# Layer 0 of a four-layer graph network: the norm, its row store and the own products are begun inside the edge search, and five of seven looks lead the additions

## The chip, the cores and the metric

One core of one Trainium2 chip. The metric is the device time of one execution in microseconds (us), lower is better. Engines are named as in the profile: PE is TensorE (matmuls; PEld its weight loads), DVE is VectorE, ACT is ScalarE, POOL is GpSimd, SP is SyncE, which here only issues DMAs. A "q" behind a name (SPq, DVEq) is the engine's instruction queue.

## What is computed

Four message-passing layers on a graph of 6,250 nodes with 256 features and 106,250 edges, each layer normalised ahead and added to its input. Only layer 0 is touched:

```python
h = jnp.maximum(_layernorm(x, axis=-1), 0.0)
# _L0_gnn_ref(h, edge_index, W, b), with edge_index = (src, dst):
#   dst, src = edge_index[0], edge_index[1]
#   agg = zeros_like(h).at[dst].set(h[src])     # the last edge written to a node wins
#   return concatenate((h, agg), axis=-1) @ W.T + b
x = x + _L0_gnn_ref(h, edge_index, L0_gnn_W, L0_gnn_b)
```

So for each node the kernel must find the last edge whose first index is that node, gather that edge's other row of h, and add h times one half of W, the gathered row times the other half, and the bias. The first product is called the own product here, the gathered rows the last rows. Layers 1 to 3 (relational, attention, plain sums, all by gathers of edge rows) are the same before and after.

## The kernel before

x stands in SBUF as X, 49 tiles of 128 nodes (50 with padding), and a second array Hh of the same size holds h. A third one, R0, is scratch in layer 0. Layer 0 is the function last_edges, one block in which each engine has its own straight list of instructions, tied by semaphores. What an engine does next is fixed by the order in which its list was written, and nothing is planned at run time.

**The search.** DVE makes one-hot matrices in 28 steps of 30 chunks (one_hots, L341 to L349), each about three instructions; PE multiplies them (L486, 30 matmuls a step) and the sums tell, for every node, in which chunk of 128 edges its last edge lies. Chunk work (L357 to L363) stands behind steps 12, 22 and 27. Between the steps DVE's list also has: pack (behind step 6, L368, L369: source and destination index in one word, in place in Hh, then stored to pack_d by SP, semaphore kept), bias_parts (behind step 8, L374 to L377: the bias as three bf16 parts), the means of x (behind step 17, STEP_MEANS, L388) and the scales of the norm (behind step 25, STEP_SCALES, L391, L392). The last result is chunk (L398), and the semaphore ready.

**The norm, on ACT.** ACT waits for all of x and for the pack store, then makes the sums of the rows (L443), waits for the means, makes the squares (L446), one root (L449), waits for the scales and writes the 50 tiles of h to Hh (L574, in normed; semaphore hn). All of these write Hh, so they could not begin before the packed edges, which lay there, were stored.

**SP's list.** Edge ends, x in four loads of twelve tiles and one rest (L255, L257; one semaphore xl for all), the pack stores (L263, L264), the bias (L266), then h to h_d in five stores of ten tiles (L269, each waiting for hn, semaphore put), then, behind ready, the weights W into wn (L272) and the three bias parts into bias3 (L275).

**The looks.** The 49 tiles go in seven batches of seven. POOL gathers for each tile the found chunk of packed edges (L306, 49 indirect DMAs, two buffers: a batch waits for the look two before it, semaphore found). DVE's find(n) (L405 to L414), a look, picks the last matching edge of each node of batch n and writes last_dst. Behind all 49 of these gathers POOL waits for the row store (put) and gathers the last rows from h_d (L314, 49 indirect DMAs into a ring of 14 buffers, each needing last_dst of its batch).

**The own products.** PE waits for weights and bias parts, turns the weights (L495, two groups of four transposes into pw, copied to wT by DVE, L428), and then for each tile turns the two halves of h (L502), which ACT copies (L458, rowsT), and makes bias and products (L519, L521) in psO; ACT copies the result over h (L466, only behind the whole row store). Two PSUM buffers; 49 such own steps.

**The second pass.** PE turns the gathered row tiles (L509), ACT copies them (L470), PE multiplies (L532), and DVE adds: add_rows(t) adds product and own product (L419), adds that to X (L420), and takes the statistics for the next norm (L422). The 49 additions stand behind all seven looks. When 16 are done SP loads layer 1's weights over Hh. The block ends with a barrier.

Of the kernel before, what the change touches and what calls it, by code (L numbers as in the profile page):

```python
# [13 lines left out]
P = 128  # L14
# [151 lines left out]
STEP_MEANS, STEP_SCALES = 17, 25  # L166


def last_edges(env):
# [10 lines left out]
    with Phase(nc, "le") as ph:  # L180
# [8 lines left out]
        ends = Hh[:, :, :].rearrange("p t d -> p (t d)")  # L189
        di, si = (ends[:, i * CH:(i + 1) * CH].bitcast(I32) for i in range(2))  # L190
# [16 lines left out]
        hit = scratch(KC * NT).bitcast(BF16).rearrange("p (b k t) -> p b k t", b=2, k=KC)  # L207
# [7 lines left out]
        wn, wT = scratch(4 * D).rearrange("p (a d) -> p a d", a=2), scratch(4 * D).rearrange("p (k d) -> p k d", k=4)  # L215
        rowsT = scratch(4 * P).rearrange("p (u k q) -> p u k q", u=2, k=2)
# [3 lines left out]
        el, fill, xl, packed, kept = (ph.sem(n) for n in ("ends_in", "filled", "x_in", "packed", "pack_stored"))  # L220
        eq, lo_s, hi_s, mm = (ph.sem(n) for n in ("equal", "lo_ready", "hi_ready", "sums"))
        ready, found, hn, put = (ph.sem(n) for n in ("chunks", "found", "rows_done", "put"))
# [13 lines left out]
        with nc.Block() as block:  # L236
            @block.sync
            def _(sp):
# [37 lines left out]
                sp.wait_ge(put, 80)  # L276
# [9 lines left out]
            def _(pool):  # L286
# [16 lines left out]
                for n, (a, b) in enumerate(batches):  # L303
# [2129 lines left out]
```

## Time and profile before

| | us |
|---|---|
| median of 3 runs (4211.11 to 4214.91) | 4212.04 |
| the profiled execution | 4214.7 |
| its span, first to last instruction | 4212.9 |
| layer 0, until DVE's last addition | about 296 |
| layer 1's sums, layer 2, layer 3's sums | the rest |

Busy shares of the whole span: PE 77%, DVE 67%, POOL 64%, PEld 44%, ACT 36%. They are averages over stages with different limits; for a change in layer 0 one reads the timelines of its own 300 us. "busy" is the time in which an instruction ran; times in brackets behind a row of a timeline are the idle time of the engine ahead of it and what ended it. In a window's row the fields are: stretch, its length, busy time and (instructions) of PE, PEld, DVE, ACT, POOL, then the granted TensorE clock as a share of 2.4 GHz, the share of busy DMA engines, and GB/s.

### The profile page before, as it was taken

The numbers are of one execution on the slowest core, as the hardware profiler recorded it, in microseconds if no ns is written. First come the engines' busy times: TensorE is split into PE (matmuls) and PEld (weight loads), VectorE is DVE, ScalarE is ACT, GpSimd is POOL, SyncE is SP. The second block draws the span as 40 slices with busy tenths as digits, with TensorE's granted clock in tenths as the row PEclk, the third lists the DMA queues.
The fourth block names the chain that finished last, engine by engine and source line by source line (L and its number), as shares of the span: only waits on it lengthen the run. The fifth ranks groups of instructions, "written<-read, shape, count | busy, mean of one in ns | idle before, by whom it ended". The sixth has DMA issues, their size and how long they took to land. (4 is left out here: it accounts for less than half of the span.)

```text
span 4212.9 us, 62699 instructions
## 1 busy us (share of the span) xinstructions
PE 3256.3 (77%) x10704; PEld 1864.7 (44%) x10705; DVE 2837.2 (67%) x7711; ACT 1502.9 (36%) x4135; POOL 2687.4 (64%) x2872
## 2 busy tenths in 40 slices
PE   3699997677777777647777777776978888888787
PEld 2464443344444444334454454444644444443343
DVE  9666554666666666668878878888955555555555
ACT  3533332222222222257777777776610000000000
POOL 0441215777777777677777777774047777777776
PEclk9999997878788878766767766777987777767776
DMA  2334443333333333344444444443133333333333
GB/s 78 104 105 163 168 159 122 111 112 110 111 112 110 111 112 110 97 131 138 134 135 138 132 138 138 132 137 83 40 92 111 111 110 111 111 110 111 111 110 98
DMA packets 201757, 490.36 MB, mean 116 GB/s; under 512 B 53712, under 2 KB 93382, under 8 KB 201598
## 3 DMA queue, kind: packets, MB, share of 16 engines
q0 software_dynamic: 133568, 366.25, 31.1%
q1 hardware_dynamic: 68030, 122.52, 8.2%
q14 instruction: 124, 1.02, 0.1%
q8 instruction: 35, 0.57, 0.1%
HBM read 407.91 MB, written 86.00 MB: 117 GB/s over the span
## 5 line engine op out<-in xcount | busy, mean ns | idle before, releaser
L1773 DVE TENSOR_TENSOR b_sums<-b_sums,a_ps 128x256 f32 x1764 | 741.6, 420 | 564.4 <-PE a_ps L1780 543.6
L1739 POOL DMA_INDIRECT Hh<-rel_t,a_r_idx x882 | 839.3, 952 | 324.5 <-issue 237.3
L1739 POOL DMA_INDIRECT a_G<-m_t,a_r_idx x882 | 835.6, 947 | 303.4 <-issue 247.9
L1339 POOL DMA_INDIRECT Hh<-z_t,at_r_idx x882 | 836.6, 949 | 271.5 <-issue 256.9
L1780 PE MATMUL a_ps<-a_G,a_S 128*128 128x256 f32 x1764 | 813.0, 568 | 206.8 <-issue 75.5
L1780 PE MATMUL a_ps<-Hh,a_S 128*128 128x256 f32 x1764 | 703.8, 500 | 298.1 <-issue 114.7
L1653 PE MATMUL at_ps<-Hh,at_S 128*128 128x260 f32 x1764 | 771.6, 564 | 168.6 <-DVE b_sums L1483 110.7
L1780 PEld LDWEIGHTS a_ps<-a_G,a_S 128*128 128x128 f32 x1764 | 379.6, 260 | 609.3 <-DVE a_S L1765 285.9
L1780 PEld LDWEIGHTS a_ps<-Hh,a_S 128*128 128x128 f32 x1764 | 341.4, 231 | 609.2 <-issue 249.9
L1653 PEld LDWEIGHTS at_ps<-Hh,at_S 128*128 128x128 f32 x1764 | 368.4, 257 | 326.2 <-DVE Hh L1473 108.2
L1483 DVE TENSOR_TENSOR b_sums<-b_sums,at_ps 128x260 f32 x882 | 373.7, 424 | 117.7 <-DVE b_sums L1483 46.0
L1762 DVE TENSOR_SCALAR a_S<-iota,a_r_dst,a_r_wgt 128x128 f32<-128x128 f32 x882 | 315.8, 359 | 130.9 <-issue 94.2
L1153 PE MATMUL t_psO<-Hh,t_rowsT 128*128 128x512 f32 x784 | 346.8, 595 | 0.0
L1377 ACT ACTIVATE at_tmp<-iota,at_r_dst 128x128 f32<-128x128 f32 x882 | 336.9, 387 | 0.0
L1384 ACT ACTIVATE at_S<-at_tmp,one_c 128x128 f32<-128x128 f32 x882 | 335.2, 385 | 1.2 <-PE at_ps L1653 1.2
L1765 DVE TENSOR_SCALAR a_S<-iota,a_r_dst 128x128 f32<-128x128 f32 x882 | 258.1, 293 | 92.8 <-PE a_ps L1780 81.0
L1473 DVE TENSOR_TENSOR Hh<-Hh,at_px 128x780 f32<-128x780 f32 x294 | 282.0, 960 | 7.7 <-PE at_px L1641 3.9
L2085 ACT COPY a_rowsT<-a_psT 128x256 f32<-128x256 f32 x49 | 18.2, 372 | 587.1 <-PE a_psT L2148 587.1
L1153 PEld LDWEIGHTS t_psO<-Hh,t_rowsT 128*128 128x128 f32 x784 | 145.9, 191 | 165.7 <-issue 165.3
L1749 ACT COPY a_r_dst<-item_dst 128x18 f32 (+1 forms) x98 | 20.2, 206 | 513.0 <-PE a_ps L1780 502.9
L1213 ACT COPY t_o<-t_psO 128x1024 f32<-128x1024 f32 x98 | 99.2, 1012 | 221.2 <-PE t_psO L1153 221.2
L1605 PE MATMUL at_pd<-at_edp,at_sel 128*128 x882 | 144.2, 188 | 13.9 <-ACT at_sel L1396 13.3
(382 smaller groups left out, 3809.0 us busy)
## 6 DMA issues: line engine op xcount, KB each, us to landing
rel_t<-t_o SPq DMA_DIRECT2D x98, 512.0 KB, 2.6
at_drow<-item_ldst_d SPq DMA_DIRECT2D x49, 576.0 KB
Hh<-rel_t,a_r_idx POOLq DMA_INDIRECT x882, 2.8
Hh<-z_t,at_r_idx POOLq DMA_INDIRECT x882
a_G<-m_t,a_r_idx POOLq DMA_INDIRECT x882, 2.8
z_t<-a_o SPq DMA_DIRECT2D x49, 132.0 KB, 2.0
h_d<-Hh SPq DMA_DIRECT2D x5, 1280.0 KB, 5.5
m_t<-t_o SPq DMA_DIRECT2D x49, 128.0 KB, 1.7
```

Source lines behind the costliest of these rows:

```text
L1153: last = pe.matmul(psO[s][:, a - s * q * D:a - s * q * D + 512], rowsT[:, t % 2, k, :], w[:, k, a:a + 512], start=(k == 0), stop=(k == 1))
L1339: pool.indirect_dma_start(out=G[:, b, k, :], out_offset=None, in_=env["z_t"][:, :], in_offset=bass.IndirectOffsetOnAxis(ap=r_idx[:, b, k:k ...
L1377: act.activation(tmp[:, slot(k, b), :], env["iota"][:, :], ACT.Abs, bias=r_dst[:, b, k:k + 1], scale=-1.0).then_inc(apart, 1)
L1384: act.activation(S[:, k % NW, :], tmp[:, slot(k, b), :], ACT.Relu, bias=env["one_c"][:, 0:1], scale=-1.0).then_inc(built, 1)
L1473: v.tensor_tensor(gw[:, w:w + Q, :].rearrange("p k (h f) -> p k h f", h=H), G[:, b, k:k + Q, 0:WZ].rearrange("p k (h f) -> p k h f", h=H), ...
L1483: v.tensor_tensor(to, to, ps[slot(k, b)][:, 0:WZ], ALU.add).then_inc(added, 1)
L1653: pe.matmul(ps[slot(k, b)][:, 0:WZ], S[:, k % NW, :], gw[:, k % NW, :], start=True, stop=True)\
L1739: pool.indirect_dma_start(out=self.G[:, k, :], out_offset=None, in_=self.table[:, :], in_offset=bass.IndirectOffsetOnAxis(ap=self.r_idx[:, ...
L1762: v.tensor_scalar(self.S[:, k % NS, :], self.env["iota"][:, :], self.r_dst[:, c:c + 1], self.r_wgt[:, c:c + 1], ALU.is_equal, ALU.mult).th ...
L1765: v.tensor_scalar(self.S[:, k % NS, :], self.env["iota"][:, :], self.r_dst[:, c:c + 1], None, ALU.is_equal).then_inc(self.built, 1)
L1773: v.tensor_tensor(to, to, self.ps[k % NS][:, :], ALU.add).then_inc(self.added, 1)
L1780: pe.matmul(self.ps[k % NS][:, :], self.S[:, k % NS, :], self.G[:, k, :], start=True, stop=True)\
```

## The change

Scratch: the edge ends and packed edges move from Hh to R0, so ACT may write Hh early; wn takes room beside the one-hot scratch (hit), wT and rowsT move to the end of R0. x gets five semaphores, the row store five (put is now a list). SP issues the bias right behind x, and the weights and bias parts ahead of the row stores. On DVE the bias parts move from step 8 to 3, the means from 17 to 9, the scales from 25 to 17. The two copies of the turned weights go from DVE to ACT, ahead of squares 20 and 40, and PE turns the weights behind search steps 12 and 15. From search step 19 on PE does one own step behind each search step (nine in all). ACT norms 14 tiles, then six between own copies. POOL's gathers are put in a new order, and DVE's additions of a batch follow when five looks are done, the sixth and seventh looks standing between batches of additions. The diff, cut where it only moves scratch or repeats a line:

```diff
-STEP_MEANS, STEP_SCALES = 17, 25
+STEP_BIAS, STEP_PACK, STEP_MEANS, STEP_SCALES, STEP_OWN = 3, 6, 9, 17, 19
+STEP_WEIGHTS, AT_WEIGHTS = (12, 15), (20, 40)
+FIRST, EACH, PUT, FINDS = 14, 6, 10, 5
...
-        hit = scratch(KC * NT).bitcast(BF16).rearrange("p (b k t) -> p b k t", b=2, k=KC)
+        hit = big[:, 0:KC * NT].bitcast(BF16).rearrange("p (b k t) -> p b k t", b=2, k=KC)
+        wn = big[:, KC * NT:KC * NT + 4 * D].rearrange("p (a d) -> p a d", a=2)
+        ends, size = big[:, at[0]:at[0] + 2 * CH], NT * D
+        di, si = (ends[:, i * CH:(i + 1) * CH].bitcast(I32) for i in range(2))
+        rowsT = big[:, size - 4 * P:size].rearrange("p (u k q) -> p u k q", u=2, k=2)
+        wT = big[:, size - 4 * P - 4 * D:size - 4 * P].rearrange("p (k d) -> p k d", k=4)
...
-                        .then_inc(xl, 16)
-                sp.dma_start(X[0:LAST, RT - 1, :], A["x"][(RT - 1) * P:N, :]).then_inc(xl, 16)
+                        .then_inc(xl[c // 12], 16)
+                sp.dma_start(X[0:LAST, RT - 1, :], A["x"][(RT - 1) * P:N, :]).then_inc(xl[4], 16)
+                sp.dma_start(bias[:, :], A["L0_gnn_b"].rearrange("(a n) -> a n", a=1)).then_inc(bl, 16)
...
-                sp.dma_start(bias[:, :], A["L0_gnn_b"].rearrange("(a n) -> a n", a=1)).then_inc(bl, 16)
-                for c in range(0, NT, 10):
-                    sp.wait_ge(hn, c + 10)
-                    sp.dma_start(env["h_d"][c * P:(c + 10) * P, :].rearrange("(t p) d -> p t d", p=P),
-                                 Hh[:, c:c + 10, :]).then_inc(put, 16)
-                sp.wait_ge(ready, 1)
+                sp.wait_ge(kept, 64)
                 sp.dma_start(wn, A["L0_gnn_W"].rearrange("(a p) d -> p a d", p=P)).then_inc(wl, 16)
                 sp.wait_ge(split, 1)
                 for q in range(3):
                     sp.dma_start(bias3[q:q + 1, :], parts[:, q, :]).then_inc(wl, 16)
-                sp.wait_ge(put, 80)
+                for c in range(0, NT, PUT):
+                    sp.wait_ge(hn, c + PUT)
+                    sp.dma_start(env["h_d"][c * P:(c + PUT) * P, :].rearrange("(t p) d -> p t d", p=P),
+                                 Hh[:, c:c + PUT, :]).then_inc(put[c // PUT], 16)
+                for q in put:
+                    sp.wait_ge(q, 16)
...
-                for n, (a, b) in enumerate(batches):
+
+                def packed_edges(n, a, b):
                     wait(pool, found, n - 1)
...
-                pool.wait_ge(put, 80)
-                for n, (a, b) in enumerate(batches):
+
+                def last_rows(n, a, b):
                     pool.wait_ge(last, n + 1)
                     for t in range(a, b):
...
+                for n in range(2):
+                    packed_edges(n, *batches[n])
+                for q in put:
+                    pool.wait_ge(q, 16)
+                last_rows(0, *batches[0])
+                packed_edges(2, *batches[2])
+                last_rows(1, *batches[1])
+                for n in range(3, len(batches)):
+                    packed_edges(n, *batches[n])
+                for n in range(2, len(batches)):
+                    last_rows(n, *batches[n])
...
-                    if j == 6:
+                    if j == STEP_BIAS:
+                        bias_parts()
+                    if j == STEP_PACK:
                         pack()
-                    if j == 8:
-                        bias_parts()
                     if j == STEP_MEANS:
...
-                for k in range(2):
-                    v.wait_ge(wt, k + 1)
-                    v.tensor_copy(wT[:, :, k * P:(k + 1) * P], pw[:, :].rearrange("p (k q) -> p k q", q=P))\
-                        .then_inc(wc, 1)
+                for n in range(FINDS):
+                    find(n, *batches[n])
                 for n, (a, b) in enumerate(batches):
-                    find(n, a, b)
-                for t in range(RT):
-                    add_rows(t)
+                    for t in range(a, b):
+                        add_rows(t)
+                    if n + FINDS < len(batches):
+                        find(n + FINDS, *batches[n + FINDS])
                 v.wait_ge(st1, RT)
                 sc1.dve(v)
...
                 act.wait_ge(cst, CONST + 1)
-                act.wait_ge(xl, 80)
-                act.wait_ge(kept, 64)
+                act.wait_ge(fill, 1)
                 for t in range(NT):
+                    if t < RT and t % 12 == 0:
+                        act.wait_ge(xl[t // 12], 16)
                     act.activation(tile_of(Hh, t), tile_of(X, t), ACT.Copy, accum_out=total[:, t:t + 1]).then_inc(totals, 1)
                 act.wait_ge(means, 1)
                 for t in range(NT):
+                    if t in AT_WEIGHTS:
+                        k = AT_WEIGHTS.index(t)
+                        act.wait_ge(wt, k + 1)
+                        act.copy(wT[:, :, k * P:(k + 1) * P], pw[:, :].rearrange("p (k q) -> p k q", q=P)).then_inc(wc, 1)
                     act.activation(tile_of(Hh, t), tile_of(X, t), ACT.Square, bias=nmean[:, t:t + 1],
                                    accum_out=squares[:, t:t + 1]).then_inc(squared, 1)
                 act.wait_ge(squared, NT)
                 act.activation(std[:, :], squares[:, :], ACT.Sqrt, bias=env["eps_c"][:, 0:1], scale=1.0 / D)\
                     .then_inc(spreads, 1)
                 act.wait_ge(scales, 1)
-                for t in range(NT):
+
+                def own_norm(t):
                     normed(env, act, tile_of(Hh, t), t).then_inc(hn, 1)
...
-                own_copy(0)
-                act.wait_ge(put, 80)
+                def own_rows(t):
+                    act.wait_ge(own_products, t + 1)
+                    act.wait_ge(put[t // PUT], 16)
+                    act.copy(tile_of(Hh, t), psO[t % 2][:, 0:D]).then_inc(own_done, 1)
+
+                for t in range(FIRST):
+                    own_norm(t)
                 for t in range(RT):
-                    if t + 1 < RT:
-                        own_copy(t + 1)
-                    act.wait_ge(own_products, t + 1)
-                    act.copy(tile_of(Hh, t), psO[t % 2][:, 0:D]).then_inc(own_done, 1)
+                    own_copy(t)
+                    if t > 0:
+                        own_rows(t - 1)
+                    for k in range(FIRST + EACH * t, min(FIRST + EACH * (t + 1), NT)):
+                        own_norm(k)
+                own_rows(RT - 1)
...
+                def turn_weights(a):
+                    pe.wait_ge(wl, 64)
                     wait(pe, wc, a)
...
+                def own_step(t):
+                    if t == 0:
+                        turn_own(0)
+                        pe.wait_ge(wc, 2)
                     if t + 1 < RT:
                         turn_own(t + 1)
                     pe.wait_ge(own_copied, t + 1)
...
+                    if j in STEP_WEIGHTS:
+                        turn_weights(STEP_WEIGHTS.index(j))
+                    if j >= STEP_OWN:
+                        own_step(j - STEP_OWN)
...
+                for t in range(GR - STEP_OWN, RT):
+                    own_step(t)
                 turn_rows(0)
```

PE's own_step holds what the body of the loop of own products held before, turn_weights what stood behind the search, and turn_rows is the same, further down.

## Rows read from the trace of the kernel before

**Rows 1.** One stretch of layer 1's sums, busy time by engine (windows): us, busy (instructions), clock
```profile
1000.00:1100.00 100.00, 74.89 (x211) 41.94 (x210) 66.01 (x208) 26.84 (x64) 75.62 (x81) 0.80 0.39 110
```

**Rows 2.** PE, in order of time: start, us, what, [idle before <- releaser]
```profile
154.21 1.11 PE L495 MATMUL le_pw<-ident,r_sums 128*128 128x128 f32 x4 [25.03 <-DMA le_bias<-le_parts]
```

**Rows 3.** DVE, in order of time: first and last addition
```profile
235.12 0.42 DVE L419 TENSOR_TENSOR r_sums<-le_psO,Hh 128x256 f32<-128x256 f32 x1 [24.33 <-PE le_psO L532]
...
295.41 0.42 DVE L420 TENSOR_TENSOR X<-X,r_sums 128x256 f32<-128x256 f32 x1
```

**Rows 4.** POOL, in order of time: gathers of packed edges
```profile
135.00 1.10 POOL L306 DMA_INDIRECT r_sums<-pack_d,le_chunk  x1 [130.04 <-DVEq L399]
...
175.97 0.94 POOL L306 DMA_INDIRECT r_sums<-pack_d,le_chunk  x1 [0.30 <-issue]
...
202.31 0.94 POOL L306 DMA_INDIRECT r_sums<-pack_d,le_chunk  x1 [0.30 <-issue]
```

**Rows 5.** DVE, in order of time: first and last instruction of the look at batch 3
```profile
178.56 0.63 DVE L405 TENSOR_SCALAR r_sums<-r_sums 128x896 int32<-128x896 int32 x1 [2.91 <-DMA r_sums<-pack_d,le_chunk]
...
184.03 0.40 DVE L414 CAST last_dst<-le_num 128x7 int32<-128x7 f32 x1
```

**Rows 6.** PE, in order of time: transposes ahead of the own products
```profile
163.24 0.38 PE L502 MATMUL le_pt<-ident,Hh 128*128 128x128 f32 x2
...
230.28 0.38 PE L502 MATMUL le_pt<-ident,Hh 128*128 128x128 f32 x2
```

**Rows 7.** PE in the search, and SP's queue: the row store
```profile
124.00 1.41 PE L486 MATMUL le_pp<-le_ohh,le_ohl 128*128 128x50 bf16 x30 [2.98 <-DVE le_ohh L349]
...
125.18 20.02 SPq L269 DMA_DIRECT2D h_d<-Hh  x5
```

**Rows 8.** DVE, in order of time, inside the search
```profile
26.98 0.93 DVE L341 TENSOR_TENSOR r_sums<-le_nlo,r_sums 128x1500 bf16<-128x1500 bf16 x1
...
53.80 0.93 DVE L341 TENSOR_TENSOR r_sums<-le_nlo,r_sums 128x1500 bf16<-128x1500 bf16 x1
...
65.11 0.67 DVE L357 TENSOR_SCALAR r_sums<-le_pp 128x500 int32<-128x500 int32 x1
...
86.55 0.18 DVE L388 TENSOR_SCALAR le_nmean<-le_total 128x50 f32<-128x50 f32 x1
```

**Rows 9.** ACT, in order of time: first table load, first square, root, norm of 14 tiles
```profile
43.23 1.28 ACT L443 ACT_TABLE_LOAD   x1 [43.10 <-DMA pack_d<-Hh]
...
86.76 0.51 ACT L446 ACTIVATE Hh<-X,le_nmean 128x256 f32<-128x256 f32 x1 [22.18 <-DVE le_nmean L388]
...
112.77 0.34 ACT L449 ACTIVATE le_first_std<-le_squares,eps_c 128x50 f32<-128x50 f32 x1
...
120.13 6.99 ACT L574 ACTIVATE Hh<-X,nmr,rstd 128x256 f32<-128x256 f32 x14 [7.01 <-DVE nmr L392]
```

**Rows 10.** DMA at the end of the first loads (windows of 0.5 us)
```profile
28.50:29.00 0.50, 0.11 (x3) 0.00 (x0) 0.50 (x1) 0.00 (x0) 0.00 (x0) 1.00 0.01 2
```

**Rows 11.** The page's costliest groups: ACT copies of 1,024 columns
```profile
L1213 ACT COPY t_o<-t_psO 128x1024 f32<-128x1024 f32 x98 | 99.2, 1012 | 221.2 <-PE t_psO L1153 221.2
```

**Rows 12.** PE, in order of time: own steps after a pause, and layer 1's first transposes
```profile
158.08 0.69 PE L502 MATMUL le_pt<-ident,Hh 128*128 128x128 f32 x2 [0.36 <-DVE r_sums L428]
...
159.02 2.08 PE L521 MATMUL le_psO<-r_sums 128*128 128x256 f32 x4
...
160.89 0.63 PE L502 MATMUL le_pt<-ident,Hh 128*128 128x128 f32 x2
...
300.77 1.18 PE L1144 MATMUL t_psT<-ident,t_rows 128*128 128x128 f32 x4 [6.18 <-ACT t_rows L574]
```

**Rows 13.** Windows around the end of layer 0: us, busy (instructions), clock, DMA
```profile
295.00:300.00 5.00, 0.00 (x0) 0.00 (x0) 3.06 (x11) 0.34 (x1) 0.00 (x0) 0.93 0.00 0
...
300.00:305.00 5.00, 4.23 (x8) 2.09 (x9) 0.00 (x0) 2.33 (x5) 4.77 (x8) 0.50 0.28 87
...
305.00:310.00 5.00, 5.00 (x11) 2.05 (x10) 0.35 (x1) 1.01 (x1) 0.00 (x0) 0.88 0.79 226
```

More of the change, by code:

```diff
@@ L188, in last_edges @@
         chunk = ph.sb("chunk", [P, NT], I32)
-        ends = Hh[:, :, :].rearrange("p t d -> p (t d)")
-        di, si = (ends[:, i * CH:(i + 1) * CH].bitcast(I32) for i in range(2))
         big, at = env["R0"][:, :], [0]
@@ L214, in last_edges @@
         ag = scratch(AG * D).rearrange("p (k d) -> p k d", d=D)
-        wn, wT = scratch(4 * D).rearrange("p (a d) -> p a d", a=2), scratch(4 * D).rearrange("p (k d) -> p k d", k=4)
-        rowsT = scratch(4 * P).rearrange("p (u k q) -> p u k q", u=2, k=2)
         res = scratch(2 * D).rearrange("p (u d) -> p u d", u=2)
@@ L219, in last_edges @@
             "ld", "padded", "identity", "pool_link", "const", "floats", "transposed", "dve", "columns"))
-        el, fill, xl, packed, kept = (ph.sem(n) for n in ("ends_in", "filled", "x_in", "packed", "pack_stored"))
+        el, fill, packed, kept = (ph.sem(n) for n in ("ends_in", "filled", "packed", "pack_stored"))
+        xl = [ph.sem(f"x_in{i}") for i in range(5)]
         eq, lo_s, hi_s, mm = (ph.sem(n) for n in ("equal", "lo_ready", "hi_ready", "sums"))
-        ready, found, hn, put = (ph.sem(n) for n in ("chunks", "found", "rows_done", "put"))
+        ready, found, hn = (ph.sem(n) for n in ("chunks", "found", "rows_done"))
+        put = [ph.sem(f"put{i}") for i in range(NT // PUT)]
         gat = [ph.sem(f"gathered{i}") for i in range(2)]
@@ L480, in _ @@
                         last.then_inc(tr, 1)
-                for j in range(GR):
-                    b, c = j % 2, j % GB * NT
-                    pe.wait_ge(lo_s, j + 1)
-                    pe.wait_ge(hi_s, j + 1)
-                    for k in range(KC):
-                        last = pe.matmul(pp[j // GB][:, c:c + NT], ohl[:, b, k, :], ohh[:, b, k, :], start=(k == 0),
-                                         stop=(k == KC - 1))
-                    last.then_inc(mm, 1)
-                pe.wait_ge(wl, 64)
-                for a in range(2):
+                def turn_weights(a):
+                    pe.wait_ge(wl, 64)
                     wait(pe, wc, a)
@@ L503, in turn_own @@
                     last.then_inc(own_turned, 1)
-                def turn_rows(t):
-                    pe.wait_ge(gs[t % AG], 16 * (t // AG + 1))
-                    wait(pe, copied, t - 1)
-                    for k in range(2):
-                        last = pe.transpose(pt[t % 2][:, k * P:(k + 1) * P], ag[:, t % AG, k * P:(k + 1) * P], ident[:, :])
-                    last.then_inc(turned, 1)
-                turn_own(0)
-                pe.wait_ge(wc, 2)
-                for t in range(RT):
+                def own_step(t):
+                    if t == 0:
+                        turn_own(0)
+                        pe.wait_ge(wc, 2)
                     if t + 1 < RT:
@@ L523, in _, with turn_rows @@
                     last.then_inc(own_products, 1)
+                for j in range(GR):
+                    b, c = j % 2, j % GB * NT
+                    pe.wait_ge(lo_s, j + 1)
+                    pe.wait_ge(hi_s, j + 1)
+                    for k in range(KC):
+                        last = pe.matmul(pp[j // GB][:, c:c + NT], ohl[:, b, k, :], ohh[:, b, k, :], start=(k == 0),
+                                         stop=(k == KC - 1))
+                    last.then_inc(mm, 1)
+                    if j in STEP_WEIGHTS:
+                        turn_weights(STEP_WEIGHTS.index(j))
+                    if j >= STEP_OWN:
+                        own_step(j - STEP_OWN)
+                def turn_rows(t):
+                    pe.wait_ge(gs[t % AG], 16 * (t // AG + 1))
+                    wait(pe, copied, t - 1)
+                    for k in range(2):
+                        last = pe.transpose(pt[t % 2][:, k * P:(k + 1) * P], ag[:, t % AG, k * P:(k + 1) * P], ident[:, :])
+                    last.then_inc(turned, 1)
+                for t in range(GR - STEP_OWN, RT):
+                    own_step(t)
                 turn_rows(0)
```

1 line of the change is left out of this document (added).

## The prediction, made before the kernel after was seen

> **What bounds the kernel now.** I read the windows of the later stages first. In a 100 us stretch of layer 1's sums POOL starts 81 gathers and the granted TensorE clock is 0.80 [rows 1]: one gather each 1.25 us sets the pace, not PE, and the stages after layer 0 start behind a barrier. A microsecond won or lost in layer 0 should reach the end of the span one for one.
>
> Then the waits and the timelines of the first 300 us. The reader is to see four stretches. Up to about 134.8 us the search's one-hot steps keep DVE busy. Then PE waits 25.0 us, until the weights, the split bias and the row store queued ahead of them have landed at 154.2 [rows 2]. Then 49 own steps run on PE and ACT until about 233. Then 49 additions run on DVE, from 235.1 until 295.4. DVE had waited 24.3 us for that first addition [rows 3]. So between the two DVE stretches the bound is PE, started late. POOL is not it: its gathers of packed edges start at 135.0, released by the search's last result, and end at about 203 [rows 4].
>
> **What the change does to the end of layer 0.** Let s be the start of the first gather of packed edges: 135.0 before. From s to the last addition's second instruction it is 295.4 - 135.0 = 160.4 us now.
>
> After the change the additions stand behind five looks. Ahead of the fifth look's data POOL issues seven batches of seven: five of packed edges and two of last rows. The pitch is (202.31 - 175.97)/21 = 1.254 us [rows 4], so the 49th gather starts at s + 48 x 1.254 = s + 60.2. The look at batch 3 begins 178.56 - 175.97 = 2.6 us after the start of its seventh gather, and takes 184.43 - 178.56 = 5.9 us [rows 4, 5]. Additions can begin at s + 68.7. Looks six and seven stand between additions: 2 x 5.9 = 11.7. The additions themselves are unchanged, 1.247 us each: 295.41 - 235.12 = 60.3 up to the last one's second instruction [rows 3]. Together s + 140.7, against s + 160.4: **19.7 us less**.
>
> Is anything else later than s + 68.7? The own steps take (230.28 - 163.24)/45 = 1.490 us each [rows 6]. PE's products of search step 26 start at 124.0 and take 1.41 [rows 7]; a step takes (65.11 - 53.80)/3 = 3.77 [rows 8], so those of step 27 are done at 129.2, 5.8 us ahead of s. The ninth own step and the 40 behind it take 61.1 us, so PE is through near s + 56, with 12 us to spare. Even all 49 behind the search, 73 us, would end at s + 67. So the nine that are put inside the search are worth nothing on the path; what is worth something is that rows, weights and store are ready by then. The norms, at 6.99/14 = 0.50 us each [rows 9], six between two own steps, end near 126 us, the last of five row stores lands some 10 us behind, far ahead of POOL's wait for them (s + 17.5). In the gather queue, POOL reaches each batch of last rows after its look: the first at s + 17.5, with the look's end at s + 16; the others have 5 us and more. POOL issues 98 gathers in all, until about s + 123, and DVE needs s + 140: DVE is the bound. The ring of 14 row buffers is free in time, since tile t needs only tile t - 13 turned. The weights' two copies leave DVE, where they stood on no path after 134.8 but the own steps', and go to ACT.
>
> **What the search pays.** Four terms; the first three move s.
>
> The bias. Its split is now behind step 3, which ends at 26.98 [rows 8], and its load stands on SP's queue behind all loads of x. The DMA engines are done with these at 28.5: in the next half microsecond they move 2 GB/s [rows 10]. DVE waits there, with the whole search behind it: **1.5 us**, between 0 (it lands past the other data) and 3 (landing adds what the last window hides). The split's own 2.6 us are only moved, and so are the two instructions on means.
>
> The scales. They are now asked for at step 17, not 25. The sums of x are no trouble: before, ACT made them between 43.2 and 64.6, 22.2 us ahead of the means [rows 9]; now they start as x lands and even from 28.5 on would be there by 50, before step 9 ends at 53.8 [rows 8]. The squares run at (112.77 - 1.28 - 86.76)/50 = 0.495 us from 54.0 on [rows 9]. ACT stops ahead of square 20, at 63.9, for the first half of the turned weights: PE's products of step 12 (from 65.3, 1.41 us [rows 7]) and four transposes (1.11 [rows 2]) make that 67.8. A copy of 512 columns is half of 1.01, 0.5 us [rows 11]. Square 40 is reached at 78.2; step 15 ends at 79.1 (three steps of 3.77 and 2.6 of chunk work behind 65.1 [rows 8]), so the second half is turned at 81.6. Copy and ten squares: 87.1; table load and root 1.6: 88.7. DVE stands ready at 86.6 [rows 8]: **2.1 us** of stall, between 0 and 4.
>
> PE in the search. A step of the search has 3.77 us; PE needs 1.41 for its products [rows 7] and an own step of 1.49 [rows 6], if PE is fast. After a pause an own step took 160.89 - 158.08 = 2.81 [rows 12]; then PE is 0.45 late a step, 3.6 over eight. ACT, too, needs 3.75 us a step for two copies and six norms, and waits once for the first store (a fifth of 20.0 us to issue [rows 7]). A lag of one step is allowed before DVE waits. PE is busy nearly without pause here, so I stay near the fast end: **0.5 us**, between 0 and 3.6.
>
> So s = 135.0 + 4.1 = 139.1, and the additions begin near 207.8.
>
> PE's clock. PE ends its own products about 12 us before the first addition, does two products ahead and stands. At the end of layer 0 it stood 6.2 us [rows 12]; the granted clock in that stretch is 0.93, then 0.50 in the next 5 us, which is the lower of the two levels, 1.2 GHz, and 0.88 in the next [rows 13]: it fell near 299.3 and rose near 306.2, 5.4 us after PE had started again. In 158 to 163 a pair of transposes takes 0.63 against 0.38 later [rows 6, 12], so PE ran at that level there too. At it four products take 160.89 - 159.02 = 1.87 us and two transposes 0.63 [rows 12], 2.50 a tile against DVE's 1.25. The first slow product starts 0.9 us into an addition; two are in store. Laid out, the third addition is 0.4 late, the fourth 1.6, the fifth 2.2, and then the clock is back: 2.2 us a restart. There are three: the first addition, and the ones behind looks six and seven, where PE stands 5.8 us each. **6.6 us**. Nothing if the clock does not fall; if it doesn't rise, see below.
>
> The Trainium skill speaks against this change here: "TensorE: Matmul & The Clock Gate", under "Loop structure matters more than you think", says that a loop in which PE waits between its matmuls runs them at the halved clock. By that rule alone the sum has all three restarts; without it the gain would be 15.6. The trace agrees at one place, the 0.50 behind 6.2 us of standing [rows 12, 13].
>
> **The sum.** 19.7 - 1.5 - 2.1 - 0.5 - 6.6 = 9.0 us less. The profiled execution took 4214.7 us, 1.8 around its span of 4212.9, and would take 4205.7. It lies 2.7 above the median of the three runs, 4212.0, so I forecast 4203.0.
>
> **The rivals.**
> The clock survives the short waits (chance 0.25). 5.8 us of standing is less than the 6.2 that is known to bring it down, though it had fallen after some 4.7. Then one restart is paid: gain 13.4, 4198.6; with none 15.6, 4196.4.
>
> The search pays the upper bounds (chance 0.2): 3 + 4 + 3.6 = 10.6 in place of 4.1, gain 2.6: 4209.4. For it: three new waits, each on an engine on which the whole search is queued. Against: each was laid out at a typical row, and the one-step slack swallows a part.
>
> Slower: PE stays at the lower level through the additions (chance 0.06). Place: the second pass, where PE at 2.50 us a tile would be the bound in place of DVE at 1.25. Each slow tile costs 1.25; with 15.6 to spend it is slower from the 13th slow tile on, and all 47 cost 58.8: 4255. Against it: both in 158 to 163 and after 300.8 PE came back within some 6 us of steady work [rows 6, 12, 13], and a slow PE is steadily busy.
>
> The additions start no earlier (chance 0.04): if the own steps end not at s + 56 but at s + 78 or later, waiting for ACT or a row store, the 9.0 are used up, and the time stays within 2 us of 4212. The layout leaves 12 us to PE and 5 to most looks, so this is small.
>
> The forecast itself has 0.45.
>
> **Numbers.** 0.2%, 8.4 us, is about what a measurement of this kernel can tell from no change; faster means under 4203.6. The forecast stands just under that line, and 0.27 of its 0.45 is put there; the first rival lies wholly under it, the second and the last above. Faster 0.27 + 0.25 = 0.52, same 0.18 + 0.20 + 0.04 = 0.42, slower 0.06. The range goes from 4194 (no fall of the clock, short bias wait) to 4210 (the search's upper bounds).
>
> **What would show it.** Right: the first gather near 139; a DVE wait of 1 to 3 us behind step 3 for the bias and one near 2 at step 17; last own product near 195; first addition near 208; PE gaps near 6 us at looks six and seven with 0.5 clock behind; last addition near 286. Wrong: a first gather past 143 or before 137, additions that are paced by PE beyond four tiles, an own product later than 205, or a later stage that changes its length by more than a few us.

## The result

The kernel after takes 4202.1 us (median of 11 runs, 4199.1 to 4205.6) against 4214.5 for the kernel before in the same comparison (4211.1 to 4218.3): ratio 0.9973, 95% interval 0.9966 to 0.9981, 12.3 us less by the medians. Forecast were 4203.0 and 9.0 us less. The profiled execution took 4203.7, its span 4201.9 against 4212.9.

In what follows s is the start of the first gather of packed edges, and the end mark is the start of the last addition's second instruction. Before they were 135.0 and 295.4, 160.4 apart [rows 3, 4]. POOL of the kernel after, in order of time (start, us, what, and in brackets the idle time ahead and its releaser):

```profile
141.05 1.10 POOL L314 DMA_INDIRECT r_sums<-pack_d,le_chunk  x1 [136.09 <-DVEq L419]
```

And DVE of the same kernel, first inside the search and then around the additions:

```profile
31.31 0.17 DVE L394 MEMSET le_one<- 3x128 bf16 x1 [4.19 <-DMA le_bias<-in_L_gnn_b]
...
93.18 0.47 DVE L411 RECIPROCAL rstd<-le_first_std 128x50 f32<-128x50 f32 x1 [2.17 <-ACT le_first_std L473]
...
135.28 0.57 DVE L377 TENSOR_SCALAR r_sums<-le_pp 128x400 int32<-128x400 int32 x1 [1.11 <-PE le_pp L546]
...
204.17 0.64 DVE L425 TENSOR_SCALAR r_sums<-r_sums 128x896 int32<-128x896 int32 x1 [2.82 <-DMA r_sums<-pack_d,le_chunk]
...
209.80 0.41 DVE L439 TENSOR_TENSOR r_sums<-le_psO,Hh 128x256 f32<-128x256 f32 x1
...
212.91 0.42 DVE L439 TENSOR_TENSOR r_sums<-le_psO,Hh 128x256 f32<-128x256 f32 x1 [0.52 <-PE le_psO L572]
...
214.59 0.42 DVE L439 TENSOR_TENSOR r_sums<-le_psO,Hh 128x256 f32<-128x256 f32 x1 [0.34 <-PE le_psO L572]
...
219.59 0.61 DVE L425 TENSOR_SCALAR r_sums<-r_sums 128x896 int32<-128x896 int32 x1
...
225.12 0.42 DVE L439 TENSOR_TENSOR r_sums<-le_psO,Hh 128x256 f32<-128x256 f32 x1
...
228.22 0.42 DVE L439 TENSOR_TENSOR r_sums<-le_psO,Hh 128x256 f32<-128x256 f32 x1 [0.53 <-PE le_psO L572]
...
230.35 0.42 DVE L439 TENSOR_TENSOR r_sums<-le_psO,Hh 128x256 f32<-128x256 f32 x1 [0.79 <-PE le_psO L572]
...
286.19 0.42 DVE L440 TENSOR_TENSOR X<-X,r_sums 128x256 f32<-128x256 f32 x1
```

s is 141.05, 6.05 later than before. The first addition begins at 209.80 = s + 68.75; s + 68.7 was forecast. The fifth look stands ahead of it, and the sixth from 219.59 to 225.12 between two batches of additions, 5.5 us without a wait; the seventh, from 235.60 to 241.13, takes as long. The last addition's mark is 286.19 = s + 145.1, 9.2 us earlier than before. The reader should see the small waits for PE's L572 (before L532) behind the first two additions of batches one to three; for the third batch they are 0.53, 0.79 and 0.67 us. They had no counterpart before, where DVE ran from 235.1 on without a break [rows 3].

Inside the search there are three waits: 4.19 us for the bias behind step 3, 2.17 for the scales at step 17, and 1.11 for PE's last search products, which before took 1.59. With the 0.15 that DVE waited before the step behind the bias parts, 4.19 + 0.15 + 2.17 - 0.48 = 6.03, which is the shift of s.

PE of the kernel after, in order of time, around the first addition and the looks:

```profile
198.94 0.38 PE L559 MATMUL le_pt<-ident,r_sums 128*128 128x128 f32 x2
210.82 2.05 PE L572 MATMUL le_psO<-r_sums 128*128 128x256 f32 x4 [11.50 <-DVE X L440]
...
226.14 2.04 PE L572 MATMUL le_psO<-r_sums 128*128 128x256 f32 x4 [5.46 <-DVE X L440]
...
242.16 2.05 PE L572 MATMUL le_psO<-r_sums 128*128 128x256 f32 x4 [5.46 <-DVE X L440]
```

And the windows of that stretch (length, busy time and instructions of PE, PEld, DVE, ACT, POOL, then clock, DMA share, GB/s):

```profile
200.00:205.00 5.00, 0.00 (x0) 0.00 (x0) 2.07 (x5) 0.00 (x0) 3.78 (x5) 0.87 0.16 52
205.00:210.00 5.00, 0.00 (x0) 0.00 (x0) 4.54 (x12) 0.00 (x0) 3.78 (x5) 0.50 0.17 54
210.00:215.00 5.00, 4.18 (x14) 3.44 (x15) 3.93 (x11) 0.56 (x2) 3.78 (x5) 0.60 0.17 52
215.00:220.00 5.00, 5.00 (x26) 3.97 (x26) 4.72 (x13) 1.67 (x5) 3.78 (x5) 1.00 0.16 52
...
225.00:230.00 5.00, 3.86 (x10) 3.07 (x11) 3.80 (x11) 0.37 (x1) 3.78 (x5) 0.50 0.31 98
...
245.00:250.00 5.00, 5.00 (x21) 4.03 (x20) 3.37 (x9) 1.09 (x4) 2.93 (x3) 0.69 1.01 337
```

PE stood 11.5 us, then 5.46 and 5.46. The granted clock went to 0.50, the level of 1.2 GHz, each time: four products take 2.05 us just behind a pause. This is what a window at the end of layer 0 had shown before [rows 13].

Layer 1's first gather of its sums starts at 656.52 against 666.26, so 9.7 us earlier; the span is 11.0 shorter. The stages behind layer 0 passed the gain on and changed by a microsecond or two at most.

### The profile page after: what moved, and what is told of

Same layout as the page of the kernel before. It is cut to its first block and busy times, and to the rows that moved or that the text cites. A ratio compares the mean times of both kernels' runs of the same rounds, so it can differ in the third digit from the quotient of the medians.

```text
span 4201.9 us, 62752 instructions
## 1 busy us (share of the span) xinstructions
PE 3245.1 (77%) x10704; PEld 1857.3 (44%) x10705; DVE 2839.7 (68%) x7709; ACT 1504.0 (36%) x4137; POOL 2690.9 (64%) x2872
## 5 line engine op out<-in xcount | busy, mean ns | idle before, releaser
L1820 PE MATMUL a_ps<-Hh,a_S 128*128 128x256 f32 x1764 | 695.0, 494 | 306.4 <-issue 119.3
```

Of the source, the lines that this page charges most:

```text
L1820: pe.matmul(self.ps[k % NS][:, :], self.S[:, k % NS, :], self.G[:, k, :], start=True, stop=True)\
```

## The experiments

Times are medians over several runs beside runs of the kernel before on the same chip; the marks are from one profiled execution each, so one of them carries the chance of a single execution. Where kernels differ only in layer 0 the marks are the sharper tool.

| run | ratio to before (95%) | s | last addition | from s |
|---|---|---|---|---|
| before | 1 | 135.0 | 295.4 | 160.4 |
| after | 0.9973 (0.9966 to 0.9981) | 141.05 | 286.2 | 145.1 |
| bias8 | 0.9969 (0.9957 to 0.998) | 136.65 | 281.1 | 144.5 |
| turn10 | 0.9967 (0.9955 to 0.998) | 136.7 | 281.6 | 144.9 |
| old_order | 0.9966 (0.9954 to 0.9979) | 138.65 | 283.2 | 144.6 |
| old_order_looks7 | 0.9941 (0.9925 to 0.9958) | 139.5 | 273.4 | 134.0 |
| warm | 0.9961 (0.9947 to 0.9975) | 138.7 | 278.7 | 140.0 |
| own_after | 1.0001 (0.9991 to 1.001) | 139.9 | 299.7 | 159.8 |
| own_after_norm_first | 0.9973 (0.9962 to 0.9984) | 139.3 | 286.3 | 147.0 |
| looks7 | 0.9979 (0.997 to 0.9988) | 139.0 | 288.5 | 149.5 |
| before_weights | 0.9979 (0.9969 to 0.9989) | 135.1 | 286.8 | 151.7 |
| order_search | 0.993 (0.9913 to 0.9946) | 134.7 | 267.3 | 132.6 |
| spread | 0.9923 (0.9909 to 0.9936) | 134.7 | 265.0 | 130.3 |

**bias8.** The bias parts back behind step 8.

```diff
-STEP_BIAS, STEP_PACK, STEP_MEANS, STEP_SCALES, STEP_OWN = 3, 6, 9, 17, 19
+STEP_BIAS, STEP_PACK, STEP_MEANS, STEP_SCALES, STEP_OWN = 8, 6, 9, 17, 19
```

> The kernel after, with the bias parts back behind search step 8. Theory (what DVE waits inside the search moves everything behind it one for one): the 4.2 us wait for the bias behind step 3 is gone, since the bias landed near 31 us and step 8 ends near 46; first gather of packed edges at 136.9 instead of 141.05, last addition near 282.0 instead of 286.2, time 4 us below the kernel after (about 4198, ratio to before near 0.996). Rival (the wait only took slack that the wait for the scales at step 17 would take instead): that wait grows from 2.2 to about 6 us, first gather still near 141, time unchanged.

Measured: no wait for the bias, s at 136.65, last addition 281.1, 5 us before the kernel after. The wait for the scales stayed at 2.17, so the rival falls and the theory holds in the marks. In time it is 4200.4, a ratio of 0.9969 against 0.9973, which by itself does not tell the two apart.

**turn10.** The weights turned two steps earlier.

```diff
-STEP_WEIGHTS, AT_WEIGHTS = (12, 15), (20, 40)
+STEP_WEIGHTS, AT_WEIGHTS = (10, 13), (20, 40)
```

> The kernel after, with PE turning the weights behind search steps 10 and 13 instead of 12 and 15. Theory (the scales are late because ACT stands 3.8 and 3.5 us ahead of squares 20 and 40 for the turned weights): both ACT waits are gone, the root comes some 7 us earlier, DVE's 2.2 us wait at step 17 is gone, first gather at 138.9, last addition near 284.0, time 2 us lower. Rival (the scales are late because of the squares themselves): DVE's wait stays at 2 us and nothing moves.

ACT's two waits for pw are the ones taken away, here in ACT's timeline of the kernel after:

```profile
72.09 0.58 ACT L469 COPY r_sums<-le_pw 128x512 f32<-128x512 f32 x1 [3.84 <-PE le_pw L517]
...
85.99 0.58 ACT L469 COPY r_sums<-le_pw 128x512 f32<-128x512 f32 x1 [3.48 <-PE le_pw L517]
```

In turn10 the squares ran through, the root's table load stood at 81.89, and DVE had no wait for the scales. s was 136.7, not 138.9, since the bias wait was 2.03 us in this run instead of 4.19; 141.05 - 2.17 - 2.16 = 136.7. The theory holds. That also showed that the bias wait is not a constant. In the eight profiled executions with the split behind step 3, it was 4.19, 2.03, 1.74, 2.65, 1.96, 2.81, 2.09 and 2.23 us.

**old_order.** The gather order of before, five looks leading.

```diff
+                for n in range(len(batches)):
+                    packed_edges(n, *batches[n])
+                for q in put:
+                    pool.wait_ge(q, 16)
+                for n in range(len(batches)):
+                    last_rows(n, *batches[n])
```

> The kernel after with only the gather order of before (all 49 gathers of packed edges, then all 49 of last rows); five looks still lead. s is the start of the first gather. Theory (DVE's own work of 49 additions and two looks behind a start is the bound, and either order allows about the same start): the first row is gathered from s + 61.5 on, first addition near s + 66, last near s + 141 to s + 143 against s + 145.1 after; time 2 to 4 us lower. Rival (the matched order is what lets the additions begin early): additions begin later than s + 72 and the time is 4 us or more higher than that of the kernel after.

The first addition came at s + 68.5, neither at s + 66 nor beyond s + 72, and the last at s + 144.6: half a microsecond better than the matched order, not two to four. The start was misjudged by 2.5 us. The first row's gather started at 200.64 = s + 62.0 and its transposes at 203.39. PE met this row at the lower clock level, after it had stood 9.65 us (0.69 us for two transposes, 0.38 otherwise), and 3.8 us went by from the transposes to the addition at 207.15. How much of the 2.5 us is the clock's was not tested. What follows is that with five leading looks the order of the gathers is worth next to nothing. Both sides' sizes missed; the rival's direction is excluded.

**old_order_looks7.** As above, and FINDS = 7 in place of 5.

> The kernel after with the gather order of before and all seven looks ahead of the additions; only the early norm, store, weights and own products of the change are left. Theory (the change pays for its own ordering: DVE stands idle between looks while POOL gathers, so looks there are free, and looks between additions cost 5.9 us each plus a restart of PE's clock): look seven ends at s + 68.7, the 49 additions follow without a break, last one at s + 130 or so, near 271; time 14 to 16 us under the kernel after, about 4187, ratio to before near 0.9935. Rival (POOL's ring of last rows or the row gathers, at 1.25 us each from s + 61.5, then pace the additions): last addition at s + 140 or later, time within 4 us of the kernel after.

DVE of this run in order of time, from the seventh look on:

```profile
202.96 0.63 DVE L420 TENSOR_SCALAR r_sums<-r_sums 128x896 int32<-128x896 int32 x1 [2.75 <-DMA r_sums<-pack_d,le_chunk]
...
210.66 0.42 DVE L434 TENSOR_TENSOR r_sums<-le_psO,Hh 128x256 f32<-128x256 f32 x1 [0.54 <-PE le_psO L567]
...
235.86 0.42 DVE L434 TENSOR_TENSOR r_sums<-le_psO,Hh 128x256 f32<-128x256 f32 x1 [0.21 <-PE le_psO L567]
...
240.49 0.42 DVE L434 TENSOR_TENSOR r_sums<-le_psO,Hh 128x256 f32<-128x256 f32 x1 [3.28 <-PE le_psO L567]
```

PE of this run near 236, in order of time, and then the windows there:

```profile
234.52 0.44 PE L554 MATMUL le_pt<-ident,r_sums 128*128 128x128 f32 x2 [0.56 <-DMA r_sums<-h_d,last_dst]
...
238.05 0.69 PE L554 MATMUL le_pt<-ident,r_sums 128*128 128x128 f32 x2 [2.23 <-DMA r_sums<-h_d,last_dst]
```

```profile
236.00:238.00 2.00, 0.00 (x0) 0.00 (x0) 1.14 (x3) 0.00 (x0) 1.70 (x2) 0.89 1.04 362
238.00:240.00 2.00, 1.95 (x6) 1.69 (x7) 0.00 (x0) 0.37 (x1) 1.39 (x3) 0.50 0.90 307
```

The look at batch seven began at 202.96, the additions then ran without looks between them, and the last was at s + 134.0, 11 us sooner than in the kernel after; the time is 4189.4. That is the theory's direction and three quarters of its size. Most of the rest is one wait of 3.28 us near 240. PE waited there for gathered rows (0.56 and 2.23 us), while the DMA engines moved 362 GB/s: SP had begun the eight loads of layer 1's weights at 229.06, behind addition 16. That the loads are the cause is tested by the run spread below. The pause also cost PE its clock, for the transposes behind it took 0.69 and the clock was 0.50 in 238 to 240.

**looks7.** FINDS = 7 with the change's own gather order.

> The kernel after, gathers in the new order, but seven looks ahead of the additions. Theory (POOL's place in its list sets when a look can begin): look seven stands behind nine batches, 63 gathers, so additions begin at s + 62 x 1.254 + 2.6 + 5.9 = s + 86.3, and the last is at s + 147 to s + 148 with one restart of PE; time 2 to 3 us above the kernel after. With the old order and seven looks the same mark was s + 134.0. Rival (looks between additions are the whole loss, the order of gathers costs nothing): last addition near s + 134 here too, time 11 us lower.

First addition at 225.9 = s + 86.9, last at s + 149.5, with 0.52, 0.79 and 0.69 us of waits behind a pause of PE of 29.7 us. The theory holds: with seven looks first, the order of gathers makes 149.5 - 134.0 = 15.5 us. Neither of the two parts, order and looks, can be judged without the other.

**warm.** PE kept busy with products that nobody reads, in the three pauses.

```diff
+                    for _ in range({2: 22, 9: 10, 16: 10}.get(t, 0)):
+                        pe.matmul(pw[:, 0:D], wT[:, 0, 0:P], wT[:, 0, :], start=True, stop=True)
                     wait(pe, added, t - 1)
```

> The kernel after, with idle matmuls of PE (W times itself into the unused bank pw, results never read) ahead of the products of tiles 2, 9 and 16: 22, 10 and 10 of them, about 0.47 us each, so that PE stands for under a microsecond where it stood 11.5, 5.5 and 5.5 us. Theory (the DVE waits of 0.3 to 0.8 us behind the first additions of three batches, 4.2 us in all, come from PE running at the lower clock level after it stood): the granted clock stays 1.00 from 200 to 250 us, these waits fall under 1 us in all, and from the first gather to the last addition it is 141 us instead of 145.1; time 4 us lower. Rival (the waits come from the hand-over between PE, ACT and DVE after a break, whatever the clock): they stay, 145 us.

Windows of this run, one for each of the three places where PE had stood (in this run 197 to 208, 217 to 223 and 231 to 237), and then DVE's last addition in its timeline:

```profile
205.00:210.00 5.00, 3.19 (x15) 2.29 (x14) 4.69 (x13) 0.33 (x1) 3.78 (x5) 1.00 0.19 51
...
220.00:225.00 5.00, 3.95 (x19) 2.88 (x18) 4.71 (x12) 0.37 (x1) 3.78 (x5) 1.00 0.38 105
...
235.00:240.00 5.00, 3.94 (x19) 2.83 (x18) 4.73 (x13) 0.74 (x2) 3.83 (x4) 1.00 0.36 107
```

```profile
278.68 0.42 DVE L440 TENSOR_TENSOR X<-X,r_sums 128x256 f32<-128x256 f32 x1
```

The clock stayed at 1.00 from 195 to 245, not one wait of DVE for PE was left, and it was 140.0 us from s to the last addition instead of 145.1. The waits of the kernel after sum to 4.2 us (0.86, 1.32 and 1.99 for the three pauses); the whole effect in the marks is 5.2. The hand-over rival falls, since the hand-over was the same.

**own_after.** The nine own steps taken out of the search.

```diff
-STEP_BIAS, STEP_PACK, STEP_MEANS, STEP_SCALES, STEP_OWN = 3, 6, 9, 17, 19
+STEP_BIAS, STEP_PACK, STEP_MEANS, STEP_SCALES, STEP_OWN = 3, 6, 9, 17, GR
```

> The kernel after, with all 49 own steps behind the search instead of nine of them inside. Theory (the nine inside the search were on no path): PE ends its own products near s + 67 instead of s + 55, where s is the first gather of packed edges; the first addition comes at s + 69 to s + 71, PE hardly stands ahead of it, and the last addition is at s + 144 to s + 147 against s + 145.1; time within 2 us of the kernel after. Rival (the head start of the own products is what the gain rests on): last addition 8 us or more later.

What was expected did not come: first addition 224.4, last 299.7, and the whole gain gone. SP's queue, in order of time, says why:

```profile
97.35 58.41 SPq L280 DMA_DIRECT2D h_d<-Hh  x5
```

The five row stores took until 155.8. ACT's list has six norms behind each own copy, and an own copy waits for PE's transposes, which now came after the search. So 36 norms, the stores of their rows and all that waits for these were moved too, and this run does not tell what the own steps are worth.

**own_after_norm_first.** The same with FIRST = 50, so that no norm stands behind an own copy.

> The kernel after, with all 49 own steps behind the search and all 50 norms ahead of the first own copy on ACT. In the run with the own steps moved alone, ACT's list held 36 norms behind own copies, so norms and row stores waited for the search's end too (SP's stores went on until 155.8 us). Theory (the nine own steps are on no path by themselves; what they carried was the norms between them): row stores are out by 125 us, own products end near s + 67, first addition at s + 69 to s + 71, last at s + 143 to s + 147; time within 2 us of the kernel after. Rival (the own products' head start itself is what counts): last addition beyond s + 152, time 7 us or more above the kernel after.

The same queue in this run:

```profile
96.74 20.01 SPq L280 DMA_DIRECT2D h_d<-Hh  x5
```

The stores were out at 116.8, the first addition began at 211.0 = s + 71.7 after a wait of 2.79 us, the last was at s + 147.0; ratio 0.9973, that of the kernel after. The own steps inside the search are worth some 2 us in the marks (147.0 against 145.1). The price in own_after was that of the norms chained to them: setting FIRST to 50, and nothing else, brought the last addition from s + 159.8 to s + 147.0.

**before_weights.** The kernel before with one edit: SP loads the bias parts and W ahead of the row stores (W into room free since the search's set-up).

```diff
+                sp.wait_ge(split, 1)
+                for q in range(3):
+                    sp.dma_start(bias3[q:q + 1, :], parts[:, q, :]).then_inc(wl, 16)
+                sp.wait_ge(kept, 64)
+                sp.dma_start(wn, A["L0_gnn_W"].rearrange("(a p) d -> p a d", p=P)).then_inc(wl, 16)
                 for c in range(0, NT, 10):
```

> The kernel before, with one part of the change alone: the weights W and the three bias parts are loaded ahead of the row store (W into room that is free by then). Theory (own products began at 157 us because W and bias parts stood on SP's queue behind 6.4 MB of rows, but the row store itself would have held them until about 151): own steps run from about 151.5 instead of 157.8, everything behind shifts by 5 to 6 us, last addition near 290, time 5 to 6 us under the kernel before. Rival (the weights were the whole of the 25 us wait): own steps begin near 146 when the norms end, 11 us or more are won.

ACT in order of time, from its last norms to its first own results:

```profile
144.83 0.35 ACT L460 COPY r_sums<-le_pt 128x256 f32<-128x256 f32 x1
150.48 0.37 ACT L460 COPY r_sums<-le_pt 128x256 f32<-128x256 f32 x1 [5.30 <-DMA h_d<-Hh]
150.75 0.38 ACT L468 COPY Hh<-le_psO 128x256 f32<-128x256 f32 x1
...
153.34 0.37 ACT L468 COPY Hh<-le_psO 128x256 f32<-128x256 f32 x1 [1.94 <-PE le_psO L523]
```

ACT's last norm ended near 145, its copies then waited for the row store until 150.48, as the theory said. But the weights had been turned and tile 0's products made by then (at 145.56, in PE's timeline), so the first own result was copied at 150.75 against 161.13 before. Tile 1's products began at 151.23 against 161.77, 10.5 us earlier. Of that 8.6 were left from tile 4 on, as PE, which had stood once more, still took 2.08 us for tile 2's products where it took 1.13 before. The last addition is 8.6 us earlier, the time 4206.1 against 4214.3, 8.2 us less where 5 to 6 were expected. The own step of tile 0, made while ACT waited, was what the estimate left out. So this one reordering of SP's list, without any of the rest, has two thirds of the change's gain. Its order of gathers and looks is that of old_order_looks7, and from 151.7 to 134.0 behind s is what the early norm, store and own steps add to it.

**order_search.** Gather order of before, seven looks first, bias8 and turn10 together.

> The kernel after with the gather order of before, seven looks ahead of the additions, the bias parts behind step 8 and the weights turned behind steps 10 and 13. Theory (the terms are independent and add): no wait of DVE for bias or scales inside the search, first gather s at 134.6; last addition at s + 134 as in the run with order and looks alone, that is 268.6; time 17 us under the kernel after, about 4185. Rival (a shorter search leaves the weights or the row store late for what follows): first gather later than 136 or the last addition later than s + 137.

s was 134.7, the last addition at s + 132.6, the time 4185.1 against 4214.3. Both terms of the search are gone, and the terms add to within 1.4 us: s + 132.6 against s + 134.0, the difference being in the waits near addition 20 (1.33 and 1.89 us here, 3.28 there).

**spread.** The same with layer 1's weight loads spread out.

```diff
-                sp.wait_ge(added, 2 * R)
                 for r in range(R):
+                    sp.wait_ge(added, 2 * R + 3 * r)
```

> The run with order, looks, bias and weights turned early, and in addition layer 1's eight weight loads started one by one, each three additions behind the one before (from 16 on), instead of all behind addition 16. Theory (2.1 MB in one burst at over 300 GB/s delays the landing of gathered rows by some 2 us, and PE and DVE wait for them): the waits of 1.3 and 1.9 us behind that point are gone, last addition at s + 129.5 to s + 130.5 instead of s + 132.6, time 2 to 3 us lower, about 4182.5, ratio to before near 0.9925. Rival (the waits come from POOL's ring of row buffers): they stay, same time.

DVE of this run in order of time, the only two waits behind the first addition, and the last addition:

```profile
205.53 0.42 DVE L434 TENSOR_TENSOR r_sums<-le_psO,Hh 128x256 f32<-128x256 f32 x1 [0.35 <-PE le_psO L567]
...
207.13 0.42 DVE L434 TENSOR_TENSOR r_sums<-le_psO,Hh 128x256 f32<-128x256 f32 x1 [0.26 <-PE le_psO L567]
...
265.03 0.43 DVE L435 TENSOR_TENSOR X<-X,r_sums 128x256 f32<-128x256 f32 x1
```

Behind the start of the additions only 0.35 and 0.26 us of waits are left, and the waits near addition 20 (1.33 and 1.89 us in order_search) are gone: s + 130.3. The ratio is 0.9923 against 0.993 (4188.3 where the kernel before took 4219.6, some 5 us above its medians in the other comparisons); the intervals overlap, and the step shows in the marks alone. The rival, that the ring of row buffers made these waits, falls, as the ring was the same. This run has the lowest ratio of the study.

## Why the prediction was right

**The bound and its replacement.** "Additions can begin at s + 68.7" was the step on which the gain rested, and it measured s + 68.75. PE's own products ended near 196 where 195 was forecast. DVE was the new bound, as forecast; POOL ended its 98 gathers at 267.6, 19 us ahead of DVE.

**The search.** The sum put 4.1 us on s, and 6.05 were measured. The bias term was mis-sized: 1.5 forecast, at most 3, and 4.2 in this profile. The prediction's own sign for it, a wait of 1 to 3 us, was missed too. It was argued from the end of x's data alone. SP's queue in the kernel after shows what it left out:

```profile
18.61 4.44 SPq L263 DMA_DIRECT2D X<-in_x  x1
23.10 2.56 SPq L264 DMA_DIRECT2D le_bias<-in_L_gnn_b  x1
```

SP was itself held up: the rest of x took 4.44 us to issue and the bias, one row, 2.56, until 25.66; SP's start of the load was late by its own queue. In seven other profiles the wait was 1.7 to 2.8, and it varied with SP: there the bias was issued by 22.95 to 23.85, and in all eight DVE went on 5.65 to 5.95 us after that moment. Why SP needs so long for these two loads, and not always equally long, stays open. The scales were forecast at 2.1 and measured at 2.17, with ACT's two waits of 3.84 and 3.48 where 3.9 and 3.4 were laid out. PE's lag was forecast at 0.5 later and came out 0.5 earlier: the 30 products of a late search step take 0.93 us instead of 1.41, which no row of before showed. The wait for the last of them is 1.11 us where before it was 1.59, and with the own steps out of the search (own_after, own_after_norm_first) it is 1.59 again.

**PE's clock.** Three restarts were forecast, at 2.2 us each, and three came. They cost 0.86, 1.32 and 1.99 us in DVE waits, 4.2 in all against 6.6, and 5.2 by the run warm. The time at the lower level was taken as 5.4 us each time, as in [rows 13]. In windows of 1 us the clock was back 3.2, 4.9 and 5.9 us after the three restarts (near 214.0, 231.0 and 248.1). So the third restart cost nearly the 2.2 us laid out, and the term was too large because the first two were shorter. How long each lasts is not fixed by the kernel: in bias8 and turn10, with the same pauses, the longest waits fell behind the second pause and the shortest behind the third, with sums of 3.8 and 4.0 us. The rival in which the clock survives the short waits is refuted: it fell at all three. The rule of the Trainium skill ("TensorE: Matmul & The Clock Gate", "Loop structure matters more than you think"), that long waits between matmuls make PE run at the halved clock, held at each of the three pauses: 0.50 in the windows above for the first two, and for the third 0.69 over 245 to 250, with 2.05 us for four products behind it. The short waits inside the search, 1.31 us ahead of the products at 130.55 and 134.31, left these at 0.93 us.

**The sum.** 9.0 us less were forecast. The last addition is 9.2 us earlier. That the two are so close is luck: the search's terms were 1.95 us too small, and what was taken behind s was 2.2 us too large, 1.4 of it for the clock (6.6 against the 5.2 of warm) and 0.6 for looks six and seven (11.7 against 2 x 5.53 = 11.1). The rest up to 11.0 in the span and 12.3 in the medians lies behind layer 0 and within the 7 us over which the runs of one kernel spread; it was not traced further. The measured ratio of 0.9973 lies beyond the 0.2% that the prediction drew as its line, on the side to which it gave 0.52.

**What the prediction did not see.** It took the new order of gathers and looks for the way to its 19.7 us. Its own terms had the better answer in them: while POOL gathers packed edges DVE stands, so looks there cost nothing, while two looks between additions cost 11.1 us and two more pauses of PE. With the old order and all looks first the marks are 11 us closer, and the additions took 64.7 us from the first to the last mark instead of 76.4. The early norm, store and weights carry the gain, 26.4 us in the marks (160.4 to 134.0); the new ordering, looks between additions and gathers together, gives 11.1 of them back, and the later s 6 more; 26.4 - 11.1 - 6.05 is the 9.2 that was left. And its sentence that the nine own steps are worth nothing holds within 2 us, but only once the norms are not chained to them.

## What to carry to other kernels

Work of an engine that waits for transfers is free where the engine waits, and costs its full length between steps of the stage that sets the end: lay out both orders of the producer's queue before splitting a batch of such work. Before moving a stage, look at what stands ahead of its inputs in the queue that loads them: here the weights and bias parts, loaded behind 6.4 MB of stores, were worth 8 of 12 us. And when a step is taken out of a hand-written list, read what is written between its pieces, as it moves too.

## What the hardware showed that was not expected

PE's search products, 30 small bf16 matmuls, took 1.41 us each step through the whole search of the kernel before, while the granted clock was printed as 1.00. In the kernel after, once own products had kept PE busy, the same 30 took 0.93, and 1.41 once more at 119.24, after PE had stood 3.78 us; this time the clock is printed as 0.50. PE's timeline of that kernel, and the window behind its last row:

```profile
101.57 1.41 PE L546 MATMUL le_pp<-le_ohh,le_ohl 128*128 128x50 bf16 x30 [2.36 <-DVE le_ohh L369]
...
109.24 0.93 PE L546 MATMUL le_pp<-le_ohh,le_ohl 128*128 128x50 bf16 x30
...
119.24 1.41 PE L546 MATMUL le_pp<-le_ohh,le_ohl 128*128 128x50 bf16 x30 [3.78 <-DVE le_ohh L369]
```

```profile
120.00:125.00 5.00, 5.00 (x55) 3.66 (x52) 5.00 (x4) 2.64 (x7) 0.00 (x0) 0.50 0.73 245
```

The same instructions took 1.41 us at a printed 0.50, and 0.93 at a printed 1.00 behind it (at 126.78). So the 1.41 at a printed 1.00 in the first 100 us are the durations of the lower level, and there one reads the level from the durations. The return of the clock after a restart was not of one length: by windows of 1 us it came about 3 us after PE's restart at 210.8, 5 us after that at 226.1 and 6 us after that at 242.2.
